# Rank times one-hot made by masking in PSUM and a Relu evacuation, and slots renumbered for 15 scatters a chunk

**Trace summary.** How to read it: one execution, slowest core, us unless ns; L and a number is a source line. 1 busy time by engine, 2 the same in 40 slices (tenths; PEclk the granted TensorE clock), 3 DMA queues, 4 the chain that set the end, 5 groups by cost and what they waited for, 6 DMA issues and landing times. The chain is left out here.

```text
span 4363.9 us, 63437 instructions
## 1 busy us (share of the span) xinstructions
PE 3089.9 (71%) x15672; PEld 1944.4 (45%) x15673; DVE 2840.9 (65%) x6728; ACT 851.9 (20%) x1745; POOL 2864.5 (66%) x2606
## 2 busy tenths in 40 slices
PE   6676677775767767767777777777764438888884
PEld 3444455442333333333333333333324437777773
DVE  8899899993555555555555555555548756566663
ACT  0244344430000000000000000000006634333331
POOL 0177778787777777777777777777736774444442
PEclk9788888886666676666667676766555559999997
DMA  0123111112333333333333333333595334444446
GB/s 26 55 90 100 56 37 37 33 28 61 105 103 106 105 104 105 105 103 105 105 106 106 106 107 107 107 106 107 95 109 194 125 114 75 77 78 78 78 81 155
DMA packets 222959, 401.31 MB, mean 92 GB/s; under 512 B 54167, under 2 KB 155340, under 8 KB 220356
## 3 DMA queue, kind: packets, MB, share of 16 engines
q0 software_dynamic: 137216, 282.92, 27.1%
q1 hardware_dynamic: 78020, 100.02, 7.4%
q10 hardware_dynamic: 7552, 16.78, 1.1%
HBM read 303.88 MB, written 108.73 MB: 95 GB/s over the span
## 5 line engine op out<-in xcount | busy, mean ns | idle before, releaser
L850 PE MATMUL psum<-rows,lohot 128*128 128x256 f32 x3456 | 1601.6, 584 | 607.3 <-DVE lohot L1483 353.1
L641 POOL DMA_INDIRECT rows<-h_rows,fold x1728 | 1657.6, 959 | 551.6 <-issue 468.7
L850 PEld LDWEIGHTS psum<-rows,lohot 128*128 128x128 f32 x3456 | 781.8, 269 | 1405.7 <-DVE lohot L1483 704.7
L1492 DVE TENSOR_TENSOR acc<-acc,psum 128x256 f32 x1728 | 728.2, 421 | 819.8 <-PE psum L850 805.5
L617 POOL DMA_INDIRECT runs_out<-rec_out,addr x448 | 639.3, 1427 | 380.0 <-issue 372.7
L1483 DVE TENSOR_SCALAR lohot<-ramp,fold 128x128 f32<-128x128 f32 x1728 | 617.4, 362 | 169.6 <-issue 162.1
L676 POOL DMA_INDIRECT sums<-rows,node_st x212 | 333.0, 1571 | 396.7 <-DMA sums<-rows,node_st 325.1
L1100 ACT CAST fold<-psum 128x32 int32<-128x32 f32 x54 | 10.1, 186 | 2095.7 <-PE psum L833 2021.9
L894 PE MATMUL psum<-acc,late 128*128 x2544 | 304.2, 282 | 82.7 <-DVE late L1728 82.5
L750 PE MATMUL psum<-lovals,rows 128*128 128x192 bf16 x3136 | 288.5, 247 | 33.5 <-DVE lovals L1412 33.4
L656 POOL DMA_INDIRECT expert_in<-rows,slot_st x196 | 227.2, 1159 | 126.3 <-DVE rows L1616 63.4
(11 more groups left out here) (239 smaller groups left out, 2788.0 us busy)
## 6 DMA issues: line engine op xcount, KB each, us to landing
rows<-h_rows,fold POOLq DMA_INDIRECT x1728, 2.8
late<-expert_in SPq DMA_DIRECT2D x106, 260.0 KB, 3.2
sums<-acc SPq DMA_DIRECT2D x7, 1792.0 KB, 15.8
out_dram<-sums SPq DMA_DIRECT2D x4, 3125.0 KB, 26.2
acc<-in_x_dram SPq DMA_DIRECT2D x13, 896.0 KB
h_rows<-late SPq DMA_DIRECT2D x42, 256.0 KB
acc<-in_L_ffn_W_dram ACTq DMA_DIRECT2D x16, 512.0 KB, 8.7
weight_pairs<-acc ACTq DMA_DIRECT2D x8, 1024.0 KB, 5.2
```

Source lines behind the costliest of these rows:

```text
L641: pool.indirect_dma_start(out=rows[:, slot_k, :], out_offset=None, in_=h_rows[:, :], in_offset=bass.IndirectOffsetOnAxis(ap=rec_idx[:, b, ...
L850: mm(bank[k % 4][:, 0:D], pick[:, k % 4, :], rows[:, k % PER, :], start=True, stop=True).then_inc(s_sum, 1)
L1492: v.tensor_tensor(at, at, bank[k % 4][:, 0:D], ALU.add).then_inc(s_acc, 1)
```

**Timings so far.**

| what | before |
|---|---|
| median of 3 runs | 4369.56 us (4368.2 to 4370.42) |
| the profiled execution | 4365.73 us, its span 4363.9 us |
| PE / DVE / ACT / POOL busy, share of the span | 71% / 65% / 20% / 66% |
| POOL, run scatters (L617), 448 | 639.3 us busy, 1427 ns each, 380.0 us idle before them |
| DVE, high one-hots (L1395), 112 | 226.5 us, 2022 ns each |
| PE, rank matmuls (L733), 392 | 157.3 us, 415 ns each |
| ACT, an ACTIVATE of 256 columns from PSUM (L1188) | 471 ns each |
| ACT, a COPY of 256 columns from PSUM (L985, at 703.63 us) | 0.37 us |

**Task.**

```python
h    = layernorm(x) @ weight                      # 12500 nodes x 256
msgs = edge_weight[:, None] * h[dst]              # 200000 edges
x    = x + segment_sum(msgs, src, 12500) + b      # src is random, dst is sorted
# then: layer norm, router, two of 8 experts per node, weighted sum, added to x
```

**Patch.**

`tri_m` is `tri` with 8192 added on the diagonal, so the rank matmul adds 8192 to the place of the edge's own bin. The evacuation is `Relu(x - 8192)`: it leaves the place in the edge's own bin and zero elsewhere, and both products on VectorE are gone. The next matmul on the same bank takes 8192 off again: `rest_m` is `rest` less the identity and less 8192 on the diagonal, and a third matmul per group, by the identity, adds the one back. The slots are numbered with runs as the rows of a scatter, so that the highest-numbered ones lie in the last scatter, and that one is left out (`SCATS` is 15). The high one-hot is compared in 16-bit floats of the F16 kind; the integer steps of position to low and high part change; the copy of the addresses moves from VectorE to ScalarE. A few small buffers move, with no change in their use.

```diff
+SCATS = -(-(CHUNK * P + BINS * (RUN - 1)) // (P * RUN))
+MASK = 8192.0
...
-SORT = ("prod_a", "prod_b", "half", "quarter", "eighth", "sixth", "sum", "pos", "lo", "hi", "lo2", "hi2", "lohot") \
+SORT = ("half", "quarter", "eighth", "sixth", "sum", "pos", "group", "hi", "hi2", "lo", "lo2", "lohot") \
...
-                    for h in range(2):
-                        for r in range(RPH):
-                            pool.indirect_dma_start(
...
+                    for r in range(SCATS):
+                        pool.indirect_dma_start(
...
-                mm(counts(g % 2), tri[:, :], hot[:, g], start=False, stop=False, skip_group_check=True).then_inc(s_rank, 1)
+                mm(counts(g % 2), tri_m[:, :], hot[:, g], start=False, stop=False, skip_group_check=True).then_inc(s_rank, 1)
...
-                mm(counts(g % 2), rest[:, :], hot[:, g], start=False, stop=False, skip_group_check=True)
+                mm(counts(g % 2), rest_m[:, :], hot[:, g], start=False, stop=False, skip_group_check=True)
+                mm(counts(g % 2), ident_b[:, :], hot[:, g], start=False, stop=False, skip_group_check=True)
...
-                a.copy(place[:, g], counts(g % 2)).then_inc(s_evac, 1)
+                a.activation(place[:, g], counts(g % 2), ACT.Relu, bias=mask[:, 0:1]).then_inc(s_evac, 1)
...
+                a.copy(addr[:, b, :], addr_all[:, bass.ds(j, 1), :].rearrange("p a r -> p (a r)")).then_inc(s_rec_row, 1)
                 a.copy(rec_out[:, b, :, :, 1, :], grid[b][:, :, 2, :].rearrange("p h (r c) -> p h r c", c=RUN))\
...
+            link(v.scalar_tensor_tensor(out=tri_m[:, :], in0=ident[:, :], scalar=MASK, in1=tri[:, :], op0=ALU.mult, op1=ALU.add))
+            link(v.tensor_copy(ident_b[:, :], ident[:, :]))
+            link(v.tensor_tensor(rest_m[:, :], rest[:, :], ident[:, :], ALU.subtract))
+            link(v.scalar_tensor_tensor(out=rest_m[:, :], in0=ident[:, :], scalar=-MASK, in1=rest_m[:, :], op0=ALU.mult, op1=ALU.add))
+            link(v.memset(mask[:, :], -MASK))
...
-                v.tensor_copy(addr[:, b, :], addr_all[:, bass.ds(j, 1), :].rearrange("p a r -> p (a r)")).then_inc(s_rec, 1)
...
-                h = GRPS // 2
-                dve.wait_ge(s_evac, GRPS * j + h)
-                v.tensor_tensor(place[:, 0:h], place[:, 0:h], hot[:, 0:h], ALU.mult).then_inc(s_sort, 1)
                 dve.wait_ge(s_evac, GRPS * j + GRPS)
-                step("prod_b", v.tensor_tensor(place[:, h:GRPS], place[:, h:GRPS], hot[:, h:GRPS], ALU.mult))
...
-                v.tensor_scalar(lo_i[:, :], pos[:, :], LO - 1, None, ALU.bitwise_and).then_inc(s_sort, 1)
-                step("hi", v.tensor_scalar(hi_i[:, :], pos[:, :], 5, None, ALU.arith_shift_right))
-                v.tensor_copy(lo2[:, :, :], lo_i[:, :].unsqueeze(2).broadcast_to([P, CHUNK, 2])).then_inc(s_sort, 1)
-                step("hi2", v.tensor_copy(hi2[:, :, :], hi_i[:, :].unsqueeze(2).broadcast_to([P, CHUNK, 2])))
...
+                v.tensor_scalar(lo_i[:, :], pos[:, :], 7, LO - RUN, ALU.arith_shift_right, ALU.bitwise_and).then_inc(s_sort, 1)
+                step("hi", v.tensor_scalar(hi_i[:, :], pos[:, :], P * RPH * RUN + P * RUN - RUN, None, ALU.bitwise_and))
+                v.tensor_copy(hi2[:, :, :], hi_i[:, :].unsqueeze(2).broadcast_to([P, CHUNK, 2])).then_inc(s_sort, 1)
+                step("lo", v.scalar_tensor_tensor(out=lo_i[:, :], in0=pos[:, :], scalar=RUN - 1, in1=lo_i[:, :],
+                                                  op0=ALU.bitwise_and, op1=ALU.bitwise_or))
+                step("lo2", v.tensor_copy(lo2[:, :, :], lo_i[:, :].unsqueeze(2).broadcast_to([P, CHUNK, 2])))
```

More of the change, by code:

```diff
@@ L65 @@
 assert CHUNK * P + BINS * (RUN - 1) <= HI * LO and NCH <= CROWS
+SCATS = -(-(CHUNK * P + BINS * (RUN - 1)) // (P * RUN))
+assert SCATS <= 2 * RPH
+MASK = 8192.0
+assert HI * LO <= MASK
 MAXRUNS = (COLS * P + BINS * NCH * (RUN - 1)) // RUN
@@ L120 @@
 PAIRS = 4
-SORT = ("prod_a", "prod_b", "half", "quarter", "eighth", "sixth", "sum", "pos", "lo", "hi", "lo2", "hi2", "lohot") \
+SORT = ("half", "quarter", "eighth", "sixth", "sum", "pos", "group", "hi", "hi2", "lo", "lo2", "lohot") \
     + tuple(f"{n}{s}" for s in range(PIECES) for n in ("hihot", "vals"))
-REC = ("idx", "low", "w", "addr")
+REC = ("idx", "low", "w")
 RT_DVE = ("stats", "aggr", "rstd", "shift", "scaled", "xn")
@@ L225, in gnn_moe @@
         numbers = sb("numbers", [P, BINS, GRP], BF16)
-        steps16 = sb("steps16", [P, HI], BF16)
+        steps_lo = sb("steps_lo", [P, LO], BF16)
+        steps_hi = sb("steps_hi", [P, HI], F16)
+        tri_m = sb("tri_m", [P, P], BF16)
+        rest_m = rest
+        ident_b = sb("ident_b", [P, P], BF16)
+        mask = sb("mask", [P, 1])
         lohot = sb("lohot", [P, CHUNK, LO], BF16)
@@ L235, in gnn_moe @@
         lo2 = sb("lo2", [P, CHUNK, 2], BF16)
-        hi2 = sb("hi2", [P, CHUNK, 2], BF16)
+        hi2 = sb("hi2", [P, CHUNK, 2], F16)
         grid_sb = sb("grid_sb", [P, 2, PARTS_W, LO])
@@ L343, in gnn_moe @@
         slot_st = sb("slot_st", [P, 2, 2, LANES], I32)
[L345 to L350, removed]
+        note = after_sort(2, 2, NOTE)
+        is_top = after_sort(2, 2)
+        gate_top = after_sort(2, 2)
+        gate_second = after_sort(2, 2)
+        gate = after_sort(2, 2)
+        ex_node = after_sort(2, 2)
         node_st = sb("node_st", [P, 2, 2], I32)
@@ L499, in _ @@
             for b in range(2):
-                sp.wait_ge(s_scat[b], 16 * 2 * RPH * NCH // 2)
+                sp.wait_ge(s_scat[b], 16 * SCATS * NCH // 2)
             for ap, t in ((gamma, gamma_sb), (beta, beta_sb)):
@@ L596, in _ @@
                    allow_small_or_imprecise_dtypes=True).then_inc(s_numbers, 1)
-            g.iota(steps16[:, :], [[1, HI]], base=0, channel_multiplier=0,
+            g.iota(steps_lo[:, :], [[1, LO]], base=0, channel_multiplier=0,
                    allow_small_or_imprecise_dtypes=True).then_inc(s_numbers, 1)
-            g.iota(ramp_run, [[1, RPH], [RPH, HI]], base=0, channel_multiplier=0,
+            g.iota(steps_hi[:, :], [[P * RPH * RUN, 2], [RUN, P]], base=0, channel_multiplier=0,
                    allow_small_or_imprecise_dtypes=True).then_inc(s_numbers, 1)
-            g.iota(run_no[:, :, :], [[P * RPH, 2], [1, RPH]], base=0, channel_multiplier=RPH,
+            g.iota(ramp_run, [[P, RPH], [P * RPH, 2], [1, P]], base=0, channel_multiplier=0,
+                   allow_small_or_imprecise_dtypes=True).then_inc(s_numbers, 1)
+            g.iota(run_no[:, :, :], [[P * RPH, 2], [P, RPH]], base=0, channel_multiplier=1,
                    allow_small_or_imprecise_dtypes=True).then_inc(s_numbers, 1)
@@ L612, in scatter_runs @@
                 for b in range(2):
-                    held(pool, "pool", s_rec, done(REC, "addr", 2 * i + b))
-                    held(pool, "pool", s_rec_row, 2 * i + b + 1)
-                    for h in range(2):
-                        for r in range(RPH):
-                            pool.indirect_dma_start(
[L618 to L621, removed]
+                    held(pool, "pool", s_rec, done(REC, "w", 2 * i + b))
+                    held(pool, "pool", s_rec_row, 2 * (2 * i + b) + 2)
+                    for r in range(SCATS):
+                        pool.indirect_dma_start(
+                            out=runs_out[:, :],
+                            out_offset=bass.IndirectOffsetOnAxis(ap=addr[:, b, r:r + 1], axis=0),
+                            in_=rec_out[:, b, r // RPH, r % RPH].rearrange("p w c -> p (w c)"), in_offset=None,
+                            bounds_check=NRUN - 1, oob_is_err=False).then_inc(s_scat[b], 16)
             rounds(pool, BODIES, scatter_runs)
@@ L968, in row_words @@
                 if again is not None:
-                    held(act, "act", s_scat[b], 16 * 2 * RPH * again)
+                    held(act, "act", s_scat[b], 16 * SCATS * again)
+                a.copy(addr[:, b, :], addr_all[:, bass.ds(j, 1), :].rearrange("p a r -> p (a r)")).then_inc(s_rec_row, 1)
                 a.copy(rec_out[:, b, :, :, 1, :], grid[b][:, :, 2, :].rearrange("p h (r c) -> p h r c", c=RUN))\
@@ L1321, in _ @@
             link(v.tensor_copy(delta_T[0:BINS + 1, :, :], bank[5][0:BINS + 1, CROWS:3 * CROWS].rearrange("p (w j) -> p j w", w=2)))
-            dve.wait_ge(s_numbers, 6)
+            dve.wait_ge(s_numbers, 7)
             for j in range(NCH):
@@ L1351, in records @@
                 if again is not None:
-                    dve.wait_ge(s_scat[b], 16 * 2 * RPH * again)
+                    dve.wait_ge(s_scat[b], 16 * SCATS * again)
                 def words(w):
@@ L1387, in sort_chunk, with against @@
                                             ALU.add))
-                v.tensor_scalar(lo_i[:, :], pos[:, :], LO - 1, None, ALU.bitwise_and).then_inc(s_sort, 1)
-                step("hi", v.tensor_scalar(hi_i[:, :], pos[:, :], 5, None, ALU.arith_shift_right))
```

(12 more changed lines are left out.)

**Effect.** Faster: a run takes 0.97% less time than it did.

| what | before | after |
|---|---|---|
| median | 4368.88 us (4367.06 to 4370.42, 4 runs) | 4325.54 us (4324.87 to 4330.21, 4 runs) |
| ratio of after to before | | 0.9903, 95% interval 0.9886 to 0.992 |
| the profiled execution, its span | 4365.73 us, 4363.9 us | 4325.74 us, 4323.9 us |
| first fold of `place` to the last record written by VectorE | 829.6 us | 800.0 us |
| from there to the end of the last run scatter | 28.9 us | 25.1 us |

The kernel is 43.3 us faster, where 55 were forecast: 4325.54 us against a forecast of 4314 us. Of the 40.0 us between the two spans, 31.9 lie in the sort stage (29.6 in the chunks, 3.8 in the tail of scatters, less 1.5 of a later start). The 8.1 us behind it are left without a cause: 3.2 of them lie in the gathers and 4.9 behind these.

A forecast was written before the change was run, and what follows sets the result against it. VectorE and GpSimd were taken to share the sort stage's bound. 28.0 - 3.15 + 1.1 gives about 26 us a chunk, 55 us saved over 27 chunks, setup and tail nearly cancelling: 4314 us, range 4290 to 4342.

The forecast's parts named there:

- The bound: Sort stage, 28 chunks: VectorE busy 53.9 of 56 us per two chunks, GpSimd nearly as full, so both share the bound.
- What the products are worth: VectorE in each sort chunk: losing two products, 1.58 and 1.57 us, takes 3.15 us off; address copy and new integer step cancel.
- what TensorE gives back: Sort chunks: third matmul and slower evacuation delay TensorE's first piece of spreading, losing 1.1 us a chunk on average to waits.
- follow down to 25.2 us a chunk: GpSimd in the sort stage: one scatter and gap fewer, 1.7 us, and less delay, so it can reach about 25.2 us.
- The tail and the setup: Around the sort chunks: new setup costs 1.5 us, and one scatter fewer in the tail gives some back.

**Why the prediction was right in its way, and where its sum was off.**

**The main cause.** The kernel gained 43.3 us because both products left VectorE, the engine that sets the pace of the 28 chunks, and this was partly given back because TensorE reached the first piece of each chunk later. Between the first fold and its last record VectorE was busy for 78.1 us less (788.8 to 710.7) and waited 45.3 us more for TensorE before its high one-hots (12.1 to 57.4). With both products put back into the changed kernel, the median was 82.9 us higher, 39.6 above the kernel before; the products' own time is 1.48 + 1.50 us, 28 times, 83.4. So the third matmul, the slower evacuation and the renumbering together, with the products still there, cost 39.6 us; the third matmul alone cost 29.8 and the evacuation alone 4.9. That the 82.9 come so near to the 83.4 is in part luck: the traces show 75.3 us in the sort stage and 6.2 behind it, where the code is the same.

**The bound.** The forecast was that VectorE sets the pace with GpSimd just behind. That held. VectorE never waited for a scatter in the changed kernel, and GpSimd waited once in a pair. It took two chunks for 56 us; from fold to fold they took 57.8, as the stretch read had not been a whole pair. This alone moved nothing in the sum, since only the difference entered.

**What the products are worth.** Forecast 3.15 us a chunk. Counting only the time in which they kept VectorE busy without overlap with their neighbours, they were 2.98; the integer steps that replace the old ones cost 0.14 a chunk more than those and the address copy together. That is 2.84 in place of 3.15, and over the stage VectorE's busy time fell by 78.1 us where the sum had 85.

**The step that failed: what TensorE gives back.** It was put at 1.1 us a chunk: 1.3 us for a longer way through nine groups ahead of the piece (0.28 for two groups) and 0.5 inside the piece, less some margin. In 12 chunks in the middle of the stage VectorE's wait before the high one-hots went from 0.36 to 1.81 us a chunk, 1.45 more; over the whole stage the wait before the third one grew from 2.0 to 46.1 us, 1.6 for each of 28. Measured as medians of those 12 chunks, TensorE's way from `pick_row` (whose end releases its burst) to the end of the first piece grew by 2.1 us in the first chunk of a pair and 2.2 in the second, where 1.8 had been added up. The margin that took some of this was 0.4 and 0.7 us: 0.3 and 0.6 in which TensorE had stood idle ahead of the piece until VectorE's `lovals` was ready, and 0.1 at its end. Three things stand behind the difference.

- The estimate took the evacuation as what paces the groups. At the start of the burst, in the first chunk of most pairs, TensorE runs at 1.2 GHz and is the pace itself: the groups come 0.98 us apart with three matmuls and 0.65 with two, so such a group costs 0.33 us, not 0.14. At 2.4 GHz, 0.54 became 0.68, as estimated. In the first chunk of a pair the burst (ten third matmuls, not nine, stand ahead of the piece) grew by 1.8 us, in the second by 1.1. There most bursts ran wholly at 2.4 GHz (granted clock 1.00, where it had been 0.78), so the low clock was less often met than before. Inside the piece it was 0.3 in place of 0.5.
- The second chunk has a delay that the estimate did not have. ScalarE's copies of records, addresses and values come before the evacuations in its order, and with the products gone the ranks are ready sooner than ScalarE is: its first evacuation starts 2.8 us after `pick_row`, where it was 1.4, and the burst about 0.7 us later. From `pick_row` to the third high one-hot the median went from 11.88 to 13.40 us in the second chunk, and from 12.40 to 14.09 in the first. With the products put back ScalarE's start was 1.4 again in most pairs, but the burst then took 0.5 us longer at a lower granted clock (0.80 for 1.00), and the waits of the stage were only 6 us shorter.
- The costs do not add up, because the margin can be spent only once. The third matmul and the evacuation alone cost 34.7 us, less 4.1 for the renumbering; together they cost 39.6. The evacuation alone lengthened the way to the end of the first piece by some 0.5 us, which the margin of 0.4 and 0.7 swallowed nearly whole; once the third matmul has used the margin up, it shows in full.

**GpSimd.** The forecast had it follow down to 25.2 us a chunk, delayed less by a quieter VectorE. This was wrong: a scatter took 1458 ns on average where it had taken 1427, and the long ones among them lie beside VectorE's one-hots (2.87 us beside the one of 3.02 us), which stayed. In the changed kernel it has 1.3 us to spare in a pair of 55.0, so its floor is near 26.9 us a chunk. Had TensorE given back only the 1.1 us forecast, VectorE would have come to about 27.1 (28.9 less the 2.9 of busy time, plus 1.1), just above that floor; this is an estimate from these figures and was not run. That the scatter left out was needed is right: with 16 of them the changed kernel was 22.4 us slower, of which the traces show 16.1 in the sort stage, nearly all as a longer run of scatters behind VectorE's last record. But it is not the simple sum of a scatter's time: leaving it out without the other changes gave 4.1 us, with an interval that touches zero.

**The tail and the setup.** 1.7 us were forecast for the tail and 3.8 measured: both of the last two chunks are followed by scatters back to back, at 1.28 us each, which makes 2.6; the rest is not accounted for. The setup was to cost 1.5 us. The first fold did come 1.5 us later, but that is luck: before, the first chunk's two products (3.1 us) stood ahead of it, and now they do not. The sort's first one-hot starts 4.6 us later (150.2 in place of 145.6 us). The new setup instructions take 1.4 of these; the other 3.2 were there ahead of them, and their cause was not found.

In the sum: forecast 28 - 3.15 + 1.1 for 27 chunks, 55 us. Measured from the first fold to the last record: 78.1 us less of busy time, less 45.3 for the waits before the high one-hots, 1.9 for a longer wait for the weights' stores (8.9 us where it was 7.0) and 1.4 for a wait for ScalarE's copy of the grid; that leaves 29.6. With 3.8 in the tail, less 1.5 at the start, it is 31.9. The remaining 8 us of the 40 between the traces lie behind the sort stage and are not explained by anything that was tried; the changed kernel's time there is below that of all six other kernels with the same code, by 4.6 us or more. So the median came nearer to the forecast than the sort stage by itself did, and that part is luck.

**What to carry to other kernels.**

When work moves from the engine that sets the pace to one with idle time, look for the first result that the pacing engine needs back from it: TensorE was busy for 73% of this stage before and 80% after, and still 45 of the 78 us that VectorE gained were lost to waits for it, because its added work lay in one burst ahead of a handoff with a margin of 0.4 to 0.7 us. Look for that margin on the whole way, the waits of the helping engine included, and spend it only once. Price such a burst at the clock that is granted at its start. And an engine that only follows can fall behind without anybody waiting: compare the distance between its input being ready and its start from chunk to chunk, since the debt shows only at the end of the stage.

**What the runs showed of the hardware.**

- In the changed kernel the granted clock of TensorE was at 1.2 GHz about once in a pair of chunks, mostly behind the 5.5 us of idle time ahead of the ranks, though TensorE was busy for 80% of the stage; in the kernel before (8.6 us idle there, 73% busy) it was so about twice. 392 columns then started 327 ns apart, and mostly 166 ns apart at 2.4 GHz.
- An activation with a per-partition bias of 392 columns from PSUM took 589 ns, 102 more than a copy. The Trainium skill, "ScalarE: Activation LUTs", section "What ACT_TABLE_LOAD costs", gives 280 ns plus 0.833 a column with such a bias, an estimate of 607; the traces show a little less, and it says that each pointer operand adds about 93 ns, which is about the 102 found here between a copy and an activation with a bias.
- A scatter of 128 runs takes 0.97 us on GpSimd when VectorE is idle (the tail of every run) and up to 2.88 beside VectorE's one-hot of 3.02 us. What decides is when it starts. In the trace of the kernel before, 351 scatters started while VectorE was inside a tensor_tensor, and 350 of them ended 0.84 to 0.88 us behind that instruction's end. The products of 1.58 us are no exception: 50 scatters started inside one, took 1.19 to 1.65 us, and ended 0.84 to 0.85 us behind it. Scatters that started up to 0.5 us ahead of a high one-hot took 0.97 to 1.17 us and were not held by it. The Trainium skill, "SBUF — State Buffer", section "Who interferes with whom", says that a tensor_tensor with both inputs in SBUF takes only the read side of the port pair that it shares with GpSimd, and infers that descriptor writing is not held up by it. The traces do not agree with that inference for these scatters; the measurement decides, and why they are held was not tried.
